# One table for the first sums and the sums of the other edges, with one gather group, in a four-layer graph network

## The diff under test

Rest sums and first sums are written into the two halves of rows of 64 columns, which lie in `wide_c`, and are stored into one table `both_sums` in two stores. One group of 12 gathers takes 64 columns each. Of the scatters of the states, 12 now stand behind that group, ahead of the gathers of the second sums, 12 between the two rounds, and 21 behind the third sums. The counts that the waits name follow from this. VectorE no longer waits for the store of the rest sums before it overwrites their buffer.

```diff
--- before.py
+++ after.py
@@ -106,7 +106,7 @@
         y2_table, y3_table = (dram(n, (SLOTS, D)) for n in ("y2_table", "y3_table"))
         rest_table = dram("rest_table", (SLOTS, D))
         rank_table = dram("rank_table", (SLOTS, 1), I32)
-        rest_sums, first_sums = (dram(n, (P * NARROW, D)) for n in ("rest_sums", "first_sums"))
+        both_sums = dram("both_sums", (P * NARROW, 2 * D))
         second_sums, third_sums = (dram(n, (P * LEVEL2, D)) for n in ("second_sums", "third_sums"))
         level2_table = dram("level2_table", (P * LEVEL2 + 2, 6), I32)
         level2_ranks = dram("level2_ranks", (P * NARROW, 1), I32)
@@ -136,7 +136,7 @@
 
         live_x, live_h, live_q, live_g = (in_live(spare, n) for n in range(4))
         rows_left = rows[:, :, :].rearrange("p t r -> p (t r)")[:, TILES * D:]
-        live_s, live_rest = (in_live(rows_left, n) for n in range(2))
+        live_rest = in_live(rows_left, 1)
         live_rest_words = rows_left[:, LIVE:]
 
         packed = buf_ab[:, :, :, :].rearrange("p a t d -> p (a t d)")[:, 0:TILES * ROW].rearrange(
@@ -213,8 +213,12 @@
         second_goes, second_from, second_same = (k[:, 128:128 + LEVEL2] for k in (key_a, key_b, key_a[:, 16:]))
         second_y = key_i[:, 128:128 + LEVEL2]
         SECOND = LEVEL2 * D
-        second_x, second_s1, second_e = (live_g.rearrange("p t d -> p (t d)")[:, n * SECOND:(n + 1) * SECOND].rearrange(
-            "p (t d) -> p t d", d=D) for n in range(3))
+        second_words = live_g.rearrange("p t d -> p (t d)")
+        second_x = second_words[:, 0:SECOND].rearrange("p (t d) -> p t d", d=D)
+        second_both = second_words[:, SECOND:3 * SECOND].rearrange("p (t d) -> p t d", d=2 * D)
+        second_e, second_s1 = second_both[:, :, 0:D], second_both[:, :, D:2 * D]
+        live_both = wide_c[:, :, :].rearrange("p t d -> p (t d)")[:, 0:2 * LIVE].rearrange("p (t d) -> p t d", d=2 * D)
+        rest_s, first_s = live_both[:, :, 0:D], live_both[:, :, D:2 * D]
         second_g, second_s, second_h = (live_rest.rearrange("p t d -> p (t d)")[:, n * SECOND:(n + 1) * SECOND].rearrange(
             "p (t d) -> p t d", d=D) for n in range(3))
         second_q = live_q[:, 0:LEVEL2]
@@ -455,7 +459,6 @@
         got_level3 = sem("got_level3")
         got_second_x = sem("got_second_x")
         got_first_sums = sem("got_first_sums")
-        got_rest_sums = sem("got_rest_sums")
         got_second_sums = sem("got_second_sums")
         got_third_sums = sem("got_third_sums")
         second_listed = sem("second_listed")
@@ -688,10 +691,10 @@
                 sp.dma_start(level2_ranks.rearrange("(p t) k -> p (t k)", p=P), rank_words[:, 0:NARROW])\
                     .then_inc(level2_ranks_stored, 16)
                 store(state_made, len(X1_PARTS), state_stored, x2_table, x_state)
-                turns = ((rest_sums, live_s), (first_sums, live_s), (second_sums, second_s), (third_sums, second_s))
+                turns = ((both_sums, live_both), (second_sums, second_s), (third_sums, second_s))
                 for turn, (table, of) in enumerate(turns):
                     for n, half in enumerate(halves(of.shape[1])):
-                        sp.wait_ge(sums_made, 2 * turn + n + 1)
+                        sp.wait_ge(sums_made, 2 * turn + n + 3)
                         sp.dma_start(by_slot(table)[:, half], of[:, half]).then_inc(sums_stored, 16)
                 sp.wait_ge(h_put, 16 * (2 * NARROW + LEVEL2))
                 for c, (a, b) in enumerate(CHUNKS):
@@ -1083,17 +1086,17 @@
                 for j in range(LEVEL2):
                     gather(level3_at[:, j:j + 1], level2_ranks, level2_in[:, 1 + j, RANK_AT:RANK_AT + 1], got_level3)
                 at_second(second_x, x2_table, LAST_AT, got_second_x)
-                gp.wait_ge(sums_stored, 16 * 4)
-                at_second(second_s1, first_sums, RANK_AT, got_first_sums)
-                at_second(second_e, rest_sums, RANK_AT, got_rest_sums)
+                gp.wait_ge(sums_stored, 16 * 2)
+                at_second(second_both, both_sums, RANK_AT, got_first_sums)
                 gp.wait_ge(got_level3, 16 * LEVEL2)
                 gp.wait_ge(h_made, 4)
+                put_states(range(LEVEL2))
+                gp.wait_ge(sums_stored, 16 * 4)
+                at_third(second_sums, got_second_sums)
+                put_states(range(LEVEL2, 2 * LEVEL2))
                 gp.wait_ge(sums_stored, 16 * 6)
-                at_third(second_sums, got_second_sums)
-                put_states(range(LEVEL2))
-                gp.wait_ge(sums_stored, 16 * 8)
                 at_third(third_sums, got_third_sums)
-                put_states(range(LEVEL2, NARROW))
+                put_states(range(2 * LEVEL2, NARROW))
                 gp.wait_ge(h_put, 16 * 2 * NARROW)
                 gp.wait_ge(h_made, 5)
                 for j in range(LEVEL2):
@@ -2105,17 +2108,17 @@
 
                 live_weight = live_in.bitcast(FP32)[:, 1:1 + NARROW, WEIGHT_AT]
 
-                def weigh(of):
+                def weigh(of, to):
                     def one(n, half):
-                        link(v.tensor_tensor(live_s[:, half], of[:, half], bcast(live_weight[:, half], D), ALU.mult))
+                        link(v.tensor_tensor(to[:, half], of[:, half], bcast(live_weight[:, half], D), ALU.mult))
                     return one
 
                 def norm_then_weigh(n, half):
                     norm_live(n, half)
-                    weigh(live_h)(n, half)
-
-                def live_sums():
-                    group_prefix(live_s, NARROW, live_sums=live_q, then=lambda half: v.sem_inc(sums_made, 1))
+                    weigh(live_h, first_s)(n, half)
+
+                def live_sums(of):
+                    group_prefix(of, NARROW, live_sums=live_q, then=lambda half: v.sem_inc(sums_made, 1))
 
                 def second_sums_of(buf):
                     link(v.tensor_tensor(second_s, buf, bcast(second_weight, D), ALU.mult))
@@ -2240,20 +2243,18 @@
 
                 v.wait_ge(got_rest, 16 * NARROW)
                 for n, half in enumerate(halves(NARROW)):
-                    weigh(live_rest)(n, half)
-                live_sums()
+                    weigh(live_rest, rest_s)(n, half)
+                live_sums(rest_s)
                 link(v.memset(second_g, 0.0))
                 second_groups()
 
-                v.wait_ge(sums_stored, 16 * 2)
                 as_live_arrive(got_live, 2, norm_then_weigh)
-                live_sums()
+                live_sums(first_s)
                 v.wait_ge(got_first_sums, 16 * LEVEL2)
                 second_sums_of(second_s1)
-                v.wait_ge(got_rest_sums, 16 * LEVEL2)
                 v.wait_ge(got_second_sums, 16 * LEVEL2)
                 link(v.tensor_tensor(second_e, second_e, second_g, ALU.add))
-                v.wait_ge(sums_stored, 16 * 6)
+                v.wait_ge(sums_stored, 16 * 4)
                 second_sums_of(second_e)
                 v.wait_ge(got_second_x, 16 * LEVEL2)
                 v.wait_ge(got_third_sums, 16 * LEVEL2)
@@ -2610,9 +2611,9 @@
                 turn_wide(wide_row[:, :])
                 turn_back(carry_t[:, 0:P])
                 pair_layers()
-                group_carry(live_s, NARROW - 1)
+                group_carry(rest_s, NARROW - 1)
                 turn_wide(wide_row[:, :])
-                group_carry(live_s, NARROW - 1)
+                group_carry(first_s, NARROW - 1)
                 for _ in range(2):
                     group_carry(second_s, LEVEL2 - 1)
                 stream_layer()
```

## What the kernel has to compute

```python
h = relu(layernorm(x)); x = x + L0(h, edge_attr_16, ...)      # bond matrices
h = relu(layernorm(x)); x = x + L1(h, ...)                    # two batch norms
h = relu(layernorm(x)); x = x + L2(h, edge_weight, src, dst, 3)
h = relu(layernorm(x)); x = x + L3(h, edge_index, beta, ...)  # softmax by edge, then an MLP

def L2(emb, edge_weight, row, col, num_layers):
    X = emb
    for _ in range(num_layers):
        msgs = edge_weight[:, None] * X[col]
        X = segment_sum(msgs, row, num_segments=n)
    return X
```

## Where the time went without the edit

| What | Value |
|---|---|
| Median of three runs | 1747.49 us (1746.54 to 1747.95) |
| The profiled execution's own time | 1740.88 us |
| Its span in the trace | 1739.1 us |
| GpSimd (POOL) busy | 1275.3 us, 73% |
| VectorE (DVE) busy | 1088.5 us, 63% |
| TensorE (PE) busy | 575.8 us, 33% |
| Chain that ended last | POOL 47%, DVE 26%, issue 18%, PE 4% |

### One profiled run, no edit

One profiled execution on the slowest core, in us unless ns is written; L12 is line 12 of the kernel. 1 busy time (PEld: TensorE's weight loads), 2 busy tenths in 40 slices (PEclk: granted clock), 3 DMA queues, 4 the chain that ended last, 5 costly groups with the idle time before them and its releaser, 6 DMA issues.

```text
span 1739.1 us, 11850 instructions
## 1 busy us (share of the span) xinstructions
PE 575.8 (33%) x2388; PEld 301.4 (17%) x2388; DVE 1088.5 (63%) x3131; ACT 173.9 (10%) x362; POOL 1275.3 (73%) x1238
## 2 busy tenths in 40 slices
PE   0108870026766543480000040720000002665660
PEld 0002220012222342130000020310000001443440
DVE  7779984339999999894003885583311039878700
ACT  0000000000000131000000240520000001222210
POOL 6777775777777777777777767777777762777775
PEclk9999985555555555555555565865555555555555
DMA  1223446511111000200002203212000020100000
GB/s 39 86 73 111 160 165 211 184 20 20 20 20 19 13 14 14 97 4 4 7 2 83 86 10 110 63 38 68 24 16 12 11 102 18 32 23 22 11 13 9
DMA packets 55382, 88.49 MB, mean 51 GB/s; under 512 B 26672, under 2 KB 46296, under 8 KB 51337
## 3 DMA queue, kind: packets, MB, share of 16 engines
q0 software_dynamic: 39152, 19.23, 6.9%
q1 hardware_dynamic: 9694, 42.43, 6.4%
q10 hardware_dynamic: 6458, 26.03, 4.3%
HBM read 43.25 MB, written 45.33 MB: 51 GB/s over the span
## 4 chain that ended last, share of the span: by engine, by line
POOL 47%; DVE 26%; issue 18%; PE 4%; DMA 2%; POOLq 1%; ACT 1%; DVEq 0%; SPq 0%
POOL buf_ab L970 12%; POOL x_src L970 9%; POOL rows L970 7%; POOL out_x L976 6%; POOL h_table L976 5%; DVE x_ring L1630 5%; DVE wide_c L1635 5%; POOL key_b L970 3%; POOL key_t L970 3%; DVE buf_ab L1704 2%; POOL level_table L976 2%; DVE buf_ab L1696 2%; DVE x_src L2000 1%; PE ps_o L2473 1%; PE ps_o L2471 1%
## 5 line engine op out<-in xcount | busy, mean ns | idle before, releaser
L976 POOL DMA_INDIRECT out_x<-rows,tail_index x196 | 199.5, 1018 | 98.3 <-issue 59.0
L970 POOL DMA_INDIRECT buf_ab<-in_x,dst_raw x196 | 214.9, 1097 | 69.6 <-issue 69.6
L970 POOL DMA_INDIRECT rows<-edge_rows,row_index x196 | 199.6, 1018 | 73.3 <-issue 59.4
L970 POOL DMA_INDIRECT x_src<-in_x,src_index x196 | 200.2, 1022 | 59.7 <-issue 59.4
L2403 PE MATMUL ps_u<-bond_rows,w_t 32*128 32x512 f32 x392 | 150.5, 1132 | 107.4 <-DVE x_ring L1630 103.3
L1630 DVE TENSOR_TENSOR x_ring<-ps_u,rows 128x1024 f32<-128x1024 f32 x98 | 115.4, 1219 | 5.8 <-PE ps_u L2403 2.0
L970 POOL DMA_INDIRECT x_src<-x_table,key_i x90 | 94.1, 1045 | 33.0 <-issue 27.1
L976 POOL DMA_INDIRECT h_table<-x_src,hot x90 | 89.3, 992 | 36.4 <-issue 27.1
L1635 DVE TENSOR_REDUCE wide_c<-x_ring 128x64 f32<-128x1024 f32 x98 | 114.4, 1208 | 0.0
L2494 PE MATMUL ps_o<-hot 128*128 128x391 f16 x392 | 99.2, 374 | 20.4 <-DVE hot L1342 17.8
L1340 DVE TENSOR_SCALAR hot<-lo_iota,src_lo 128x782 f16<-128x782 f16 x196 | 86.7, 442 | 1.0 <-DVE x_ring L1355 0.2
(11 more groups left out here) (468 smaller groups left out, 1662.2 us busy)
## 6 DMA issues: line engine op xcount, KB each, us to landing
x_ring<-in_x ACTq DMA_DIRECT2D x6, 1136.0 KB, 5.4
out_x<-x_ring ACTq DMA_DIRECT2D x6, 1136.0 KB, 5.1
y_table<-x_ring SPq DMA_DIRECT2D x8, 784.0 KB, 8.9
buf_ab<-h_table SPq DMA_DIRECT2D x4, 1568.0 KB, 8.2
buf_ab<-in_x ACTq DMA_DIRECT2D x5, 1136.0 KB
out_x<-buf_ab ACTq DMA_DIRECT2D x5, 1136.0 KB, 4.3
edge_rows<-buf_ab SPq DMA_DIRECT2D x7, 700.0 KB, 3.5
buf_ab<-in_x,dst_raw POOLq DMA_INDIRECT x196, 3.4
```

Source lines behind the costliest of these rows:

```text
L970: gp.indirect_dma_start(out=to, out_offset=None, in_=table, in_offset=bass.IndirectOffsetOnAxis(ap=rows_at, axis=0), bounds_check=table.sh ...
L976: gp.indirect_dma_start(out=table, in_=of, in_offset=None, out_offset=bass.IndirectOffsetOnAxis(ap=rows_at, axis=0), bounds_check=table.sh ...
```

## Timing with the edit

The edit saved 1.1% of the run time.

The changed kernel took 1728.9 us (median of four executions, 1723.65 to 1731.78), the kernel before 1747.32 us beside it (1746.54 to 1747.95). The ratio is 0.9893, with a 95% interval of 0.9872 to 0.9915: faster by 1.1%, or by 18.4 us at the medians. The median lies 0.1 us under the forecast range. The profiled execution of the changed kernel took 1726.95 us, against 1740.88 us for that of the kernel before, which is 13.9 us less.

What follows compares the result with a forecast made beforehand. The prediction took GpSimd, issuing indirect DMAs back to back, to bound the kernel where the change acts. Removing 12 gathers at 1.30 us gave 1747.5 - 15.6 = 1731.9 us, range 1729.0 to 1735.5 us.

Steps and rivals of the forecast that it cites:

- GpSimd bounds the stretch, and the sum is 12 x 1.30 = 15.6 us: GpSimd issues indirect DMAs back to back without waiting for sums; removing 12 rest-sum gathers at 1.30 us each saves 15.6 us.
- Gathers of 64 columns cost GpSimd what those of 32 cost: Remaining gathers fetch 256 bytes at unchanged GpSimd cost; gathers of 50 columns took 1018 ns, those of 32 columns 1022 ns.
- The strongest counter-case: Wide gathers priced by bytes, 2.3 us each, plus a 3 us store wait: end near 1751 us; chance of slower 0.02.
- The moved scatters fill the slot of the removed gathers: GpSimd asks for second sums behind 12 scatters, near 1307 us, almost as before; VectorE finishes them about 1299.8 us.
- the time that the saving was taken from, and the range around it: Whole kernel: starting time 1747.5 us, less 15.6 us, gives 1731.9 us, with a range from 1729.0 to 1735.5 us.

## Review

### Why the forecast was right in its mechanism and just outside its range

The forecast was 1731.9 us, from 1729.0 to 1735.5; measured were 1728.9 us. The main cause of the measured outcome: GpSimd, which issues one indirect DMA after another on the way to the last layer, has 12 of them less, at 1.30 us each. The stretch of GpSimd work that the change touches, from the first of the 12 gathers from `level_ranks` to the first scatter of the second level, took 158.4 us in the kernel before (158.5 us when it was profiled a second time) and 143.0 us in the changed one (143.1 us the second time). With the 12 gathers of the rest sums left out of the kernel before, its two narrow tables kept and the scatters moved, it took 143.0 us as well.

**GpSimd bounds the stretch, and the sum is 12 x 1.30 = 15.6 us: right.** The traces show 15.4 us in both pairs of profiles. All of it reached the end: from the first scatter of the second level to the end of the span it is 340.2 us before and 340.1 us after.

**Gathers of 64 columns cost GpSimd what those of 32 cost: right.** The 12 wide gathers took 0.99 to 1.01 us each and landed after 2.5 us (2.4 us for the narrow ones). The strongest counter-case, gathers priced by their bytes at 2.3 us and a wait of 3 us for the larger store, didn't appear: the store did take 3.1 us to land, but that was about 14 us before it was read.

**The moved scatters fill the slot of the removed gathers: right, and needed.** The removed gathers had also covered the time in which VectorE makes the second sums and SyncE stores them. With the gathers merged and the scatters in their old places GpSimd waited 10.96 us there, and the kernel was only 4.9 us faster than before by the ratio of the times (interval 2 to 8 us). With 12 scatters moved in, which fill 15.8 us, the wait is gone.

**The step that failed: the time that the saving was taken from, and the range around it.** The forecast took the three executions of the kernel before, 1746.54 to 1747.95 us, as its steady time, subtracted 15.6 us from their median of 1747.5 and allowed 1729.0 to 1735.5 us. Executions of this kernel spread by far more: 23 later ones lie between 1740.27 and 1751.1 us, with a median of 1746.3, so the starting time was 1.2 us too high; the ten of the changed kernel lie between 1723.65 and 1733.87 us. The profile had shown a sign of it, a profiled execution of 1740.88 us, and the forecast didn't use it. A median of four executions landed at 1728.9 us, 0.1 us under the range; six more of the same kernel had a median of 1730.39 us, and all ten have one of 1730.0 us, inside it. On which side of the bound a median of four fell was chance. With the 23 executions of the kernel before beside those six, the difference at the medians is 15.9 us (by the ratio, 0.9914, it is 15.0 us, with an interval from 11.4 to 18.7 us), which agrees with the forecast term of 15.6 us. The 2.8 us by which the first difference, 18.4 us, exceeded the term belongs to no stretch that is shorter in both profiles of the changed kernel.

**Where the spread comes from is shown in part.** Six profiled executions (two of the kernel before, two of the changed kernel and two of variants of them) reached the changed stretch between 1239.1 and 1246.4 us, after the same 901 GpSimd instructions; behind the stretch they all took 339.7 to 340.2 us. The latest of them had one gather, out of 45, that took 8.44 us beside a row of VectorE scans, where its neighbours took 1.1 us. Two others had one of 2.93 us there, and three had none; the kernel before and the changed kernel each had it in one profile and not in the other. Whether such holds account for the whole spread of the times wasn't shown, since only the profiled executions have a trace.

### What to carry to other kernels

Where one engine issues indirect DMAs back to back, price a change by the number of those instructions on the way to the end, and not by their bytes, as far as this case goes (rows of 128 to 256 bytes): two tables that are read at the same rows can be one table of twice the width. Then ask what the removed instructions had covered, and put other ready work of that engine in their place; here two thirds of the gain were missing without the move of the scatters. And take the width of a forecast from the spread of executions, of which a profiled time that lies 6 us off the timed ones is a first sample.

### What the runs showed of the hardware that was not expected

An indirect DMA's issue on GpSimd can stand still for microseconds beside VectorE work, and beside scans this differs from execution to execution. The gather of 8.44 us ended 0.87 us behind the last of 32 VectorE scans that had run for 14.85 us, and the two of 2.93 us ended 0.86 and 0.87 us behind theirs. Besides, each profile has a scatter that stands still beside one long VectorE addition (the changed kernel profiled again, POOL and then DVE):

```profile
1163.24 6.01 POOL L979 DMA_INDIRECT level_table<-key_t,edge_id  x1 [0.30 <-issue]
1169.56 0.98 POOL L979 DMA_INDIRECT level_table<-key_t,edge_id  x1 [0.30 <-issue]
```

```profile
1162.24 6.16 DVE L1884 TENSOR_TENSOR rows<-rows,wide_c 128x5760 f32<-128x5760 f32 x1
```

The scatter starts 1.0 us into the addition and ends 0.85 us behind it (1169.25 against 1168.40 us), and so takes 5 us longer than its neighbours, which take 0.98 us. In all six profiles it ends 0.85 or 0.86 us behind the addition, whether it starts 0.2 or 1.1 us into it. The Trainium skill's page "SBUF — State Buffer", section "SBUF: two separate sides", says that a VectorE operation with two inputs in the on-chip buffer and a GpSimd operation that reads that buffer exclude one another, and that the second is blocked until the first has finished; the trace agrees for this addition, whose inputs both lie there. For the scans it agrees only in part: most gathers beside them took 1.1 us, and a held one stood still past several of them, to the end of the last.
